# Filled pauses, a norm in two pairs and a new product order in a two-layer transformer kernel

## The diff under test

Six places in TensorE's order, with what VectorE, ScalarE and GpSimd need for them:

1. Ahead of, between and behind the first norm's transpositions TensorE runs 16, 22 and 2 transpositions of the identity into an unread bank.
2. The second half of the norm ahead of the expansion (`NORM_EXPAND`, half 1) is done as two pairs of tiles: statistics, reciprocal root, application and transposition of the first pair go ahead of those of the second. Its banks are 6 and 7 instead of 2 and 3.
3. Two of VectorE's sums of the expansion go ahead of the application of the next norm.
4. In the joined rows the first `maxima` goes behind a group's differences; four of its unread products are left out.
5. The gate product 1 goes ahead of the last two pairs of `out_attention`.
6. The gate product 3 and the router's logits are split, each into two halves with other products between.

```diff
+BY_PAIRS = ((NORM_EXPAND, 1),)
-T_BANK = (4, 0, 0, 4, 0)
+T_BANKS = ((4, 5, 6, 7), (0, 1, 2, 3), (0, 1, 6, 7), (4, 5, 6, 7), (0, 1, 2, 3))
...
# GpSimd
-            rstds(NORM_EXPAND, 1, 0)
+            for part in range(2):
+                rstds(NORM_EXPAND, 1, 0, part)
...
# ScalarE
             for n in sorted(DIFFERENCE):
-                if n == MAX_TILES + 4:
+                if n == MAX_TILES + 8:
                     maxima_to_rows(0)
                 excess_of(n)
...
# TensorE
+            def first_pair_transposes(norm, i):
+                n = T_OF_NORM[norm]
+                pe.wait_ge(norm_done, norm * TT + HT * i + 2)
+                for c in range(KC):
+                    for t in range(2):
+                        pe.transpose(bank[T_BANKS[n][KC * i + c]][:, t * P:(t + 1) * P],
+                                     n_tok[:, HT * i + t, c * P:(c + 1) * P], ident[:])
...
-            for i in range(IB):
-                transposes(NORM_IN, i)
+            def keep_array_busy_early(products):
+                for _ in range(products):
+                    pe.transpose(bank[3][:, 0:P], ident[:], ident[:])
+            keep_array_busy_early(16)
+            transposes(NORM_IN, 0)
+            keep_array_busy_early(22)
+            transposes(NORM_IN, 1)
+            keep_array_busy_early(2)
...
             expand_out(0)
-            keep_array_busy(5)
+            first_pair_transposes(NORM_EXPAND, 1)
+            keep_array_busy(2, 5)
             transposes(NORM_EXPAND, 1)
-            keep_array_busy(1)
+            keep_array_busy(1, 5)
...
             for n in JOINED:
-                if n == MAX_TILES + 4:
-                    pe.wait_ge(excess_done, DIFFERENCES_AHEAD_OF_MAXIMA)
-                    keep_array_busy(4, OUT_BANK)
-                    maxima(0)
-                    keep_array_busy(1, OUT_BANK)
-                if n == MAX_TILES + 8:
-                    keep_array_busy(2, OUT_BANK)
                 for part in range(2):
                     for k in range(2):
                         difference(n + k, part)
+                if n == MAX_TILES + 4:
+                    pe.wait_ge(excess_done, DIFFERENCES_AHEAD_OF_MAXIMA)
+                    keep_array_busy(2, OUT_BANK)
+                    maxima(0)
+                    keep_array_busy(1, OUT_BANK)
...
             gate_up(0)
+            pe.wait_ge(o_done, UNITS)
+            gate_up(1, (0,))
             pe.wait_ge(att1_done, UNITS)
             for tp in range(2, 4):
                 for t in range(2):
                     out_attention(tp, t)
-            pe.wait_ge(o_done, UNITS)
-            for j in range(1, 3):
-                gate_up(j)
+            gate_up(1, (1,))
+            gate_up(2)
+            gate_up(3, (0,))
             transposes(NORM_ROUTER, 1)
-            for j in range(3, 6):
-                gate_up(j)
+            gate_up(3, (1,))
             pe.wait_ge(x3_done, 1)
-            for t in range(TT):
-                last = split_product(...)
-            last.then_inc(route_full, 1)
+            router_logits(range(HT))
+            gate_up(4)
+            gate_up(5)
+            router_logits(range(HT, TT)).then_inc(route_full, 1)
...
# VectorE
             sums(0, range(7, PAIRS))
+            norm_apply(NORM_EXPAND, 1, x_tok, n_tok, part=0)
             residual1(3)
-            norm_apply(NORM_EXPAND, 1, x_tok, n_tok)
+            norm_apply(NORM_EXPAND, 1, x_tok, n_tok, part=1)
             residual2(0)
             xT_los(T_EXPAND, 1)
             residual2(1)
+            sums(1, range(2))
             norm_apply(NORM_PROJECT, 0, x_tok, n_tok)
-            sums(1, range(4))
+            sums(1, range(2, 4))
```

More of the change, by code:

```diff
@@ L99, with rstd_count, tokens_of @@
 HT = TT // IB
+BY_PAIRS = ((NORM_EXPAND, 1),)
+def rstd_count(norm, s, part=None):
+    last = (norm, s)
+    halves = [(n, i) for n in range(norm + 1) for i in range(IB) if (n, i) <= last]
+    count = sum(2 if half in BY_PAIRS else 1 for half in halves)
+    return count - 1 if last in BY_PAIRS and part == 0 else count
+def tokens_of(s, part=None):
+    if part is None:
+        return range(s * HT, (s + 1) * HT)
+    return range(s * HT + 2 * part, s * HT + 2 * part + 2)
 MH = P // DH
@@ L751, in x_centres, with rstds @@
                 pool.tensor_tensor(centre[:, half], zeros[:], scaled_mean[:, half], ALU.subtract).then_inc(centre_done, 1)
[L753 to L757, removed]
+            def rstds(norm, s, which_eps, part=None):
+                tokens = tokens_of(s, part)
+                at, n = slice(tokens[0], tokens[-1] + 1), len(tokens)
+                pool.wait_ge(stats_done, norm * TT + tokens[-1] + 1)
+                pool.tensor_tensor(var_eps[:, at], mv[:, at, 1], eps[:, which_eps, 0:n], ALU.add)\
                     .then_inc(eps_added, 1)
-                pool.wait_ge(eps_added, norm * 2 + s + 1)
-                pool.tensor_tensor(rstd[:, half], var_eps[:, half], neg_half[:], ALU.pow)\
+                pool.wait_ge(eps_added, rstd_count(norm, s, part))
+                pool.tensor_tensor(rstd[:, at], var_eps[:, at], neg_half[:, 0:n], ALU.pow)\
                     .then_inc(rstd_done, 1)
@@ L908, in xT_his @@
                         act.wait_ge(xT_full, 4 * n + k + 1)
-                        act.activation(xT[0][:, c, at], bank[T_BANK[n] + k][:], ACT.Copy).then_inc(xT_hi_done, 1)
+                        act.activation(xT[0][:, c, at], bank[T_BANKS[n][k]][:], ACT.Copy).then_inc(xT_hi_done, 1)
                     elif c:
@@ L913, in xT_his @@
                         for to in (xT[0][:, c, at], gtmp[n][:, k, :]):
-                            act.activation(to, bank[T_BANK[n] + k][:], ACT.Identity, bias=beta[:, c:c + 1],
+                            act.activation(to, bank[T_BANKS[n][k]][:], ACT.Identity, bias=beta[:, c:c + 1],
                                            scale=gamma[:, c:c + 1]).then_inc(last_affine, 1)
@@ L1138, in transposes @@
                 for c in range(KC):
-                    for t in range(HT):
-                        last = pe.transpose(bank[T_BANK[n] + KC * i + c][:, t * P:(t + 1) * P],
+                    for t in range(HT) if (norm, i) not in BY_PAIRS else (2, 3):
+                        last = pe.transpose(bank[T_BANKS[n][KC * i + c]][:, t * P:(t + 1) * P],
                                             (n_tok[:, HT * i + t] if normed is None else normed[:, t])
@@ L1149, in x_cols, with keep_array_busy @@
                 return lambda part, c: xT[part][:, c, lo:hi]
-            for i in range(IB):
-                transposes(NORM_IN, i)
+            def keep_array_busy(products, idle=7):
+                for _ in range(products):
+                    pe.matmul(bank[idle][:], ident16[:], wkv0[0][:, 0, :], start=True, stop=True)
+            def keep_array_busy_early(products):
+                for _ in range(products):
+                    pe.transpose(bank[3][:, 0:P], ident[:], ident[:])
[4 more added lines that the diff above has]
+            keep_array_busy_early(2)
             pe.wait_ge(split_kv.done, 1)
@@ L1325, in difference @@
                     row_product(n, ks_negated[g], False, True).then_inc(rows_full, 1)
-            def keep_array_busy(products, idle=7):
-                for _ in range(products):
-                    pe.matmul(bank[idle][:], ident16[:], wkv0[0][:, 0, :], start=True, stop=True)
             pe.wait_ge(attT0_done, 4)
@@ L1470, in _, with gate_up @@
             values(UNITS * BURSTS - 1)
-            def gate_up(j):
+            def gate_up(j, products=(0, 1)):
                 e, i, m = GATE_ORDER[j]
@@ L1475, in gate_up @@
                     pe.wait_ge(hmoe_done, j - 1)
-                for w, at, sig in ((wg, 4, gate_full), (wu, 5, up_full)):
+                for w, at, sig in [((wg, 4, gate_full), (wu, 5, up_full))[k] for k in products]:
                     split_product(bank[at + 2 * (j % 2)][:],
@@ L1490, in _, with router_logits @@
                     out_attention(tp, t)
-            pe.wait_ge(o_done, UNITS)
-            for j in range(1, 3):
-                gate_up(j)
+            gate_up(1, (1,))
+            gate_up(2)
+            gate_up(3, (0,))
             transposes(NORM_ROUTER, 1)
-            for j in range(3, 6):
-                gate_up(j)
-            pe.wait_ge(x3_done, 1)
-            for t in range(TT):
-                last = split_product(bank[0][:, t * EXPERTS:(t + 1) * EXPERTS],
-                                     (lambda part, c: xT[part][:, c, t * P:(t + 1) * P], KC),
-                                     lambda part, c: wr[part][:, c, :])
-            last.then_inc(route_full, 1)
+            gate_up(3, (1,))
+            def router_logits(tokens):
+                for t in tokens:
+                    last = split_product(bank[0][:, t * EXPERTS:(t + 1) * EXPERTS],
+                                         (lambda part, c: xT[part][:, c, t * P:(t + 1) * P], KC),
```

(31 more changed lines are left out.)

## The computation

```python
x = x + L0_attn(layernorm(x))   # linear attention (relu(q), relu(k)), then a 256->1024->256 FFN with gelu
x = x + L0_ffn(layernorm(x))    # s = x@Win; g = sum_h relu(s*W1+b1)*W2; g@Wout
x = x + L1_attn(layernorm(x))   # 16 heads of 16, keys and values from a 64-wide latent, softmax, Wo
x = x + L1_ffn(layernorm(x))    # 8 experts: silu(x@Wg)*(x@Wu)@Wd, weighted by a router
# router: inh = sigmoid(x@Wr/temperature); weights from inh; fallback: best two experts
```

## Baseline

| | before |
|---|---|
| time, median of 3 runs | 475.29 us (474.82 to 475.73) |
| the profiled execution's own time | 474.25 us |
| its span, slowest core (core 5) | 472.5 us, mean granted TensorE clock 0.933 |
| core 4 | 472.4 us, clock 0.930 |
| core 0 | 466.7 us, clock 0.985 |
| spans of the other five cores | 465.0 to 468.2 us, clock 0.982 to 0.989 |
| busy, core 5 | TensorE 425.4 us (90%), VectorE 333.2, ScalarE 269.7, GpSimd 165.0 |
| the chain that ended last, core 5 | TensorE 73%, ScalarE 11%, VectorE 11%, GpSimd 1% |

### Its profile

How to read it: one execution, slowest core, us unless ns; L and a number is a source line. 1 busy time by engine, 2 the same in 40 slices (tenths; PEclk the granted TensorE clock), 3 DMA queues, 4 the chain that set the end, 5 groups by cost and what they waited for, 6 DMA issues and landing times.

```text
span 472.5 us, 7131 instructions; the slowest of 8 cores (465.0 to 472.5 us)
## 1 busy us (share of the span) xinstructions
PE 425.4 (90%) x2653; PEld 202.3 (43%) x2653; DVE 333.2 (71%) x663; ACT 269.7 (57%) x476; POOL 165.0 (35%) x187
## 2 busy tenths in 40 slices
PE   1699999999868999988888888899899999999996
PEld 1348746657334322221212122123355566556655
DVE  5854475845787889999999999966564954344435
ACT  2574255276354467888888888896536222322240
POOL 2997826993416100201012010165032322322240
PEclk9988888888888788999999999999999999999999
DMA  7992000000101124100000000000000000000002
GB/s 223 292 278 61 1 0 1 1 0 1 45 1 33 44 70 107 42 1 24 8 18 26 1 24 9 18 1 2 0 2 1 0 1 2 1 1 0 1 0 90
DMA packets 16597, 16.95 MB, mean 36 GB/s; under 512 B 2865, under 2 KB 15026, under 8 KB 16562
## 3 DMA queue, kind: packets, MB, share of 16 engines
q1 hardware_dynamic: 16418, 16.39, 12.4%
q10 hardware_dynamic: 144, 0.10, 0.1%
HBM read 12.16 MB, written 1.05 MB: 28 GB/s over the span
## 4 chain that ended last, share of the span: by engine, by line
PE 73%; ACT 11%; DVE 11%; issue 3%; POOL 1%; DMA 1%; SPq 0%; DVEq 0%; ACTq 0%; POOLq 0%
PE bank L1126 38%; PE bank L1410 12%; ACT r L1070 9%; PE bank L1398 9%; PE bank L1230 4%; PE bank L1140 2%; DVE r L1560 2%; DVE r L1681 2%; PE bank L1420 2%; PE bank L1309 1%; DVE row_max L1774 1%; DVE xT L1580 1%; DVE bn L1541 1%; DMA x_tok<-in_L_attn_x_dram 1%; PE bank L1184 1%
## 5 line engine op out<-in xcount | busy, mean ns | idle before, releaser
L1070 ACT ACTIVATE r<-bank 128x512 f32<-128x512 f32 x256 | 130.9, 602 | 19.0 <-PE bank L1398 18.9
L1774 DVE TENSOR_REDUCE row_max<-bank 128x1 f32<-128x512 f32 x224 | 136.1, 680 | 1.6 <-PE bank L1309 0.6
L1398 PE MATMUL bank<-q_stack,k_stack 64*128 64x512 f16 x256 | 74.8, 385 | 13.9 <-ACT r L1070 12.5
L1309 PE MATMUL bank<-k_stack,q_stack 64*128 64x512 f16 x256 | 78.8, 395 | 1.9 <-DVE row_max L1774 1.0
L1410 PE MATMUL bank<-r 128*32 128x512 f32 x512 | 68.8, 609 | 2.0 <-ACT r L1070 0.9
L882 POOL TENSOR_TENSOR r<-r 128x512 f16<-128x512 f32 x32 | 37.4, 1170 | 75.8 <-ACT r L1088 74.3
L1081 ACT ACTIVATE r<-bank 128x512 f32<-128x512 f32 x32 | 19.0, 597 | 76.0 <-PE bank L1126 76.0
L1398 PEld LDWEIGHTS bank<-q_stack,k_stack 64*128 64x128 f16 x256 | 18.0, 94 | 90.4 <-ACT r L1070 77.8
L1845 DVE TENSOR_TENSOR r<-r,bank 128x512 f32<-128x512 f32 x32 | 21.9, 685 | 46.4 <-PE bank L1126 45.1
L1126 PE MATMUL bank<-xT,wg_hi 128*128 128x512 f16 x128 | 43.3, 379 | 0.0
L1126 PE MATMUL bank<-xT,wu_hi 128*128 128x512 f16 x128 | 43.3, 379 | 0.0
(11 more groups left out here) (239 smaller groups left out, 731.2 us busy)
## 6 DMA issues: line engine op xcount, KB each, us to landing
k_stack<-in_L_ffn_Wg_dram SPq DMA_DIRECT2D x1, 2048.0 KB, 10.7
q_stack<-in_L_ffn_Wu_dram SPq DMA_DIRECT2D x1, 2048.0 KB, 19.9
q_stack<-r SPq DMA_DIRECT2D x18, 64.0 KB, 2.3
k_stack<-r SPq DMA_DIRECT2D x18, 64.0 KB, 2.3
x_tok<-in_L_attn_x_dram SPq DMA_DIRECT2D x4, 256.0 KB, 4.0
wd_hi<-in_L_attn_w_dram SPq DMA_DIRECT2D x1, 1024.0 KB, 9.9
wd_lo<-in_L_attn_w_dram SPq DMA_DIRECT2D x1, 1024.0 KB, 12.8
r<-in_L_ffn_Wd_dram SPq DMA_DIRECT2D x4, 256.0 KB, 2.8
```

Source lines behind the costliest of these rows:

```text
L1070: act.activation(probs[:, tile % P_SLOTS, :], col_bank((exp_done, tile + 1))[:], ACT.Exp, scale=SCALE).then_inc(exp_done, 1)
L1309: return pe.matmul(bank[row_bank[n]][:], qs[rows, g, hh % PH, it * P:(it + 1) * P], keys[rows, hh % PH], start=first, stop=last)
L1398: pe.matmul(col_bank((exp_done, tile + 1))[:], ks[rows, g, hh % PH, jt * P:(jt + 1) * P], qs[rows, g, hh % PH, ib * NB:(ib + 1) * NB], sta ...
L1774: dve.tensor_reduce(row_max[:, u % 2, it, hh, jb:jb + 1], bank[row_bank[n]][:], AX_X, ALU.max)\
```

## On the chip

New time over old: 0.9895, so faster.

| | before | after |
|---|---|---|
| time, median of 4 runs | 475.51 us (474.82 to 476.16) | 470.56 us (470.27 to 471.13) |
| ratio, 95% interval | | 0.9895 [0.988, 0.9909] |
| the profiled execution's own time | 474.25 us | 470.27 us |
| its span, slowest core | 472.5 us (core 5) | 468.5 us (core 3) |

The account below looks back on a forecast made before the run. TensorE was taken to bound the slowest core, the one with the low clock. Terms of 2.0, 1.2, 1.0, 1.05 and 0 us summed to 5.2 us, less one: 4.2 us faster, 471.1 us, between 468.2 and 474.6 us.

Parts of the forecast that it names:

- What bounds the kernel: Slowest core, at the low clock: TensorE bounds it from 18 us up to the expansion and from 336 us to the end.
- The start: First norm's transpositions and first key and value products: 0.9 us plus 1.3 us, less 0.2 us for fills: 2.0 us gained.
- The expansion: Norm in pairs puts 0.7 of 1.38 us ahead; next norm's wait takes in about two sums; together 1.2 us gained.
- the next norm's wait of 1.41 us: At the expansion: this wait was to take in about two sums, within the stage's 1.2 us.
- The joined rows: VectorE idles 1.36 us behind four fills and the maxima; the row maxima's DMA keeps part: 1.0 us gained.
- The second projection: Gate products cover 1.05 us of TensorE's idle at the second projection.
- the router's split: The split moves equal work: 0 gained.
- The discount of one microsecond: Taken off the 5.2 us sum for ends that other waits catch, leaving 4.2 us.
- The way to a slower time: Fills draw out the low clock on slow cores: 8.7 us added against 5.2 gained, 478.8 us; slower by over 0.2%: 0.10.

## Looking back

### Why the prediction was right, and where it missed

The forecast was 471.1 us, 4.2 us faster, out of a sum of 5.2 us less one for ends that other waits might catch. The kernel took 470.56 us instead of 475.51, 4.95 us less. The main cause is three TensorE waits on cores at the low clock (a granted clock of 0.81) that were filled or shortened. Putting back each part alone cost 1.70 us (the early transpositions left out), 1.11 us (the joined rows in their old order, with four more unread products) and 1.78 us (the second projection ahead of the gate product again), together 4.59 of the 4.95 us. That the undiscounted 5.2 us came so close is in part luck: the expansion gave 0.9 us less than its term and the second projection 0.7 us more.

- **What bounds the kernel.** That TensorE bounds it on the slowest core, at the low clock, fits the measurements: 1.70 us taken from its start came through to the end, and from the first down product to the last product every core of every profile took 103.97 or 103.98 us, whatever had changed ahead of it. That TensorE's share of busy time rose from 90 to 92% is no sign of it, as the early transpositions alone count for 8.6 us. That the slowest core is one at the low clock does not hold on every chip: on one the old kernel took 469.46 to 474.98 us with no core at the low clock.
- **The start, forecast 2.0 us.** Without the early transpositions the kernel took 1.70 us longer; in the traces the first product of the first FFN moved from 63.25 to 61.80 us, 1.45 us. The transpositions gave the 0.9 us expected (1.97 to 1.09 us). The products gave less than 1.3 us: they start at full clock, but the drop to 0.81 came at 22 instead of 27 us, and from there products lie 0.26 instead of 0.22 us apart. With some fourteen more products at the low clock that is 0.6 to 0.7 us, an estimate from the two timelines.
- **The expansion, forecast 1.2 us: the step that failed.** With norm and sums put back the kernel took 470.89 us, so they gave 0.33 us, within the scatter. On cores that keep their clock the two expansion outputs are 18.30 instead of 19.52 us apart, but the first of them comes 0.28 us later (56.33 instead of 56.05 us behind the first FFN's start), as VectorE's statistics of the first pair (0.18 and 0.15 us) now stand ahead of its last sums: 0.94 us net. That the next norm's wait of 1.41 us would take in two sums was wrong. They wait for ScalarE, 1.01 us on core 1, so the norm's application starts 10.86 instead of 10.64 us behind the first output, and TensorE's wait ahead of its transpositions grew from 1.34 to between 1.5 and 2.3 us. The gain of the sums comes behind the transpositions: a wait of 1.30 us for VectorE's low parts is gone.
- **The half clock in that stage** is what the term left out: the sums put the expansion's products, at whatever clock they run, on the norm's path. On five of the eight cores the clock fell to half in this stage, and four of them, the slowest core among them, lost 0.5 to 1.5 us; the old kernel had the half clock on one of its two cores at the low clock and lost nothing. What makes the clock fall stays open: without the early transpositions the waits were as long and no core fell. With more fills in TensorE's two waits of this stage none of the four cores then at the low clock fell, yet the time stayed 470.55 us, on another chip; so the half clock's share of the measured time is not shown.
- **The joined rows, forecast 1.0 us.** 1.11 us by the run with the old order and its four unread products; in the traces the stretch from the first row to the first column product is 24.52 us, 25.68 with these put back and 25.98 before, so 1.16 of its 1.46 us are theirs.
- **The second projection, forecast 1.05 us.** 1.78 us with the old order back, 1.23 us in the traces. The profile's idle of 1.05 us there counts from a product's modelled end, 0.38 us after its start; the next one could have started 0.22 us after it, so the gap to fill was 1.2 us. That is nearly all of the 1.23 us and leaves the router's split the nothing that was forecast for it. What made the run's figure larger still is not shown; scatter of the slowest of eight cores would do.
- **The discount of one microsecond** was for gains that other waits would catch. The loss came mainly at the expansion, which gave 0.33 of 1.2 us; the other terms were together forecast at 4.05 us and gave 4.59 us.
- **The way to a slower time**, the fills drawing out the low clock, came in part, at a small price. The low clock began at 22 to 25 us in the profile after, at 27 us before and at 27 to 29 us with the early transpositions left out; the earlier start costs the 0.6 to 0.7 us estimated above, and in every profile it ended between 181 and 189 us. The profile after has it on all eight cores instead of two, but the old kernel had it on all eight as well in the runs beside those that put one part back. On one chip it did spread: the old kernel had it on at most two cores there, the changed kernel with more fills at the expansion on two to eight, and the ratio was 0.9945 instead of 0.9895. Whether the early transpositions, another part or the added fills did that is not shown.

### What to carry to other kernels

Compare cores at the same granted clock, stretch by stretch between fixed products, before reading a gain from spans: six of eight cores here had another clock in the two profiles. A pause of TensorE just ahead of a dense run can be worth filling although it gets no shorter, for the clock behind it: the second eight transpositions started at 16.22 instead of 16.30 us, but took 1.09 instead of 1.97 us. When work is moved into another engine's wait, look at what that work waits for. The two sums moved here put slow products, which the old order hid in a wait, on the path of the next norm, and of a gain of 1.2 us between two outputs 0.33 us was measured.

### What the runs showed of the hardware

- The granted clock of 0.81 came to cores in pairs, not to a whole die: in the profile with TensorE's two waits at the expansion filled cores 0, 1, 4 and 5 had 0.928 to 0.933 on average, and cores 2, 3, 6 and 7 0.982 to 0.985; in the one before only cores 4 and 5 had it. The Trainium skill, "TensorE: Matmul & The Clock Gate", section "Seeing it yourself", tells of a peak-current limit that takes the whole die to 13/16 of 2.4 GHz. The level agrees (0.81 in the profiles, 13/16 = 0.8125); the extent does not, since cores of one die differed, and the measurement decides. The time would be about the same by either, as it is the slowest core's.
- The low clock depends on more than the kernel: the old kernel's runs had it on all eight cores beside the four runs that put one part back (475.47 us), and on none to two of them beside the run with those two waits filled (473.64 us).
- The first sixteen early transpositions bought nothing on core 3: after 3.87 us of idle the eight behind them took 1.97 us, against 1.94 us without any. The twenty-two that ran up to 0.56 us before the next eight brought these to 1.09 us. That is not certain on every core: with those two waits filled, core 6's took 1.97 us after 2.24 us of idle, and core 1's 1.09 us after 2.44 us.
- GpSimd's reciprocal root of half the elements took 0.71 instead of 1.02 us, far from half; splitting a norm in pairs saves little on that engine.
